# Order of zeroing stores, place of weight preparation and a merged stage boundary in an attention and expert kernel

## The edit

The zeroing stores move from the fill steps, two in each and ahead of the loads, to steps 0 to 11 of attention 0, one in each and after the loads. The first expert's weights are loaded at step 1 of attention 0 and split in eight parts in its steps 5 to 12. The last stage's weights are loaded at step 2 of attention 1 and prepared in its steps 7 to 14. Steps -4 to 2 of the last stage run inside steps 63 to 69 of attention 1, on every engine after that engine's attention work of the step; the stage's own `run_steps` starts at 3. For that, the last stage's step functions stand ahead of the attention loops, and its tiles no longer overlap the attention's.

```diff
-def run_steps(eng, count, lead, tail, warm, step, span=2):
+def run_steps(eng, count, lead, tail, warm, step, span=2, start=None):
...
-    for s in range(-lead, first):
+    for s in range(-lead if start is None else start, first):
...
+    LAST_WEIGHTS, LAST_SPLIT = 2, 7
+    F_AFTER = 67
+    FIRST_WEIGHTS, FIRST_SPLIT, SPLIT_PARTS = 1, 5, 8
...
 SyncE, fstep(s):
+                    if s.known and s.off < B + TAIL[1] - F_AFTER:
+                        sp.wait_ge(y1["x1_stored"].of(b), y1["x1_stored"].at(b))
 SyncE, step(s):
-                    if n == 0 and s.known and s.off < ZERO_PARTS // 2 - LEAD:
-
-                        if s.off == -LEAD:
-                            sp.wait_ge(s_zero_tile, 1)
-                        for part in (2 * (s.off + LEAD), 2 * (s.off + LEAD) + 1):
-                            sp.dma_start(slots_tiles[:, part * zero_part:(part + 1) * zero_part, :],
-                                         zeros[:].unsqueeze(1).to_broadcast([P, zero_part, D])).then_inc(s_zeroed, 16)
-                    if s.known and s.off == B - LEAD:
-
-                        if n == 0:
-                            weights(At(0, 0))
-                        else:
-                            layer1_weights()
+                    if n == 0 and s.known and s.off == FIRST_WEIGHTS:
+                        weights(At(0, 0))
+                    if n == 1 and s.known and s.off == LAST_WEIGHTS:
+                        layer1_weights()
...
+                    if n == 0 and s.known and 0 <= s.off < ZERO_PARTS:
+                        sp.wait_ge(s_zero_tile, 1)
+                        part = s.off
+                        sp.dma_start(slots_tiles[:, part * zero_part:(part + 1) * zero_part, :],
+                                     zeros[:].unsqueeze(1).to_broadcast([P, zero_part, D])).then_inc(s_zeroed, 16)
+                    if n == 1 and s.known and s.off >= F_AFTER - 4:
+                        fstep(At(0, s.off - F_AFTER))
...
 every engine:
-            run_steps(sp, B, 4, 5, 11, fstep, SPAN)
+            run_steps(sp, B, 4, 5, 11, fstep, SPAN, start=B + TAIL[1] - F_AFTER)
...
 ScalarE, at the end of step(s):
+                    if n == 0 and s.known and FIRST_SPLIT <= s.off < FIRST_SPLIT + SPLIT_PARTS:
+                        k = s.off - FIRST_SPLIT
+                        cols = slice(k * 4096 // SPLIT_PARTS, (k + 1) * 4096 // SPLIT_PARTS)
+                        act.wait_ge(z["w_came"].of(At(0, 0)), z["w_came"].at(At(0, 0)))
+                        nc.scalar.activation(w_hl[:, 0, 0, cols], w_raw[:, cols], ACT.Copy)\
+                            .then_inc(s_first_hi if k < SPLIT_PARTS - 1 else z["wh_done"].sem, 1)
+                    if n == 1 and s.known and s.off == LAST_SPLIT + 2:
+                        act.wait_ge(s_fset2, 2)
+                        nc.scalar.activation(w1_hi[:, 0], w1f[:, 0], ACT.Copy).then_inc(s_fset, 1)
...
 TensorE, in fstep(s) and at the end of step(s):
+                    else:
+                        pe.wait_ge(y1["x1_done"].of(At(0, B - 1)), y1["x1_done"].at(At(0, B - 1)))
+                    if n == 1 and s.known and s.off == F_AFTER - 1:
+                        pe.wait_ge(s_fset, 5)
+                        pe.wait_ge(s_fset2, 15)
+                        pe.wait_ge(y["exp_done"].of(At(0, B - 1)), y["exp_done"].at(At(0, B - 1)))
+                    if n == 1 and s.known and s.off >= F_AFTER - 4:
+                        fstep(At(0, s.off - F_AFTER))
...
-            pe.wait_ge(y1["x1_done"].of(At(0, B - 1)), y1["x1_done"].at(At(0, B - 1)))
-            pe.wait_ge(s_fset, 4)
-            pe.wait_ge(s_fset2, 13)
...
 VectorE, at the end of step(s):
+                        lo = nc.vector.tensor_tensor(w_hl[:, 0, 1, cols], w_raw[:, cols], w_hl[:, 0, 0, cols], ALU.subtract)
...
+                    if n == 1 and s.known and s.off == LAST_SPLIT + 3:
+                        dve.wait_ge(s_fset, 3)
+                        nc.vector.tensor_tensor(w1_lo[:, 0], w1f[:, 0], w1_hi[:, 0], ALU.subtract).then_inc(s_fset2, 1)
...
-                    split_weights(At(0, 0))
                     turned(At(0, 0))
...
-            dve.wait_ge(s_fw, 16 * 11)
-            nc.vector.tensor_tensor(w1f[:], w1f[:], w1_first[:], ALU.subtract).then_inc(s_fset2, 1)
-            nc.vector.tensor_tensor(gw_in[:], gw_in[:], gw_first[:], ALU.subtract).then_inc(s_fset2, 1)
...
-            nc.vector.tensor_tensor(w1_lo[:], w1f[:], w1_hi[:], ALU.subtract).then_inc(s_fset2, 1)
```

More of the change, by code:

```diff
@@ L93, in at @@
         return b.ring(len(self.sems), 16 * self.per, self.base + 16 * self.per)
-def run_steps(eng, count, lead, tail, warm, step, span=2):
+def run_steps(eng, count, lead, tail, warm, step, span=2, start=None):
     if span is None:
-        for s in range(-lead, count + tail):
+        for s in range(-lead if start is None else start, count + tail):
             step(At(0, s, 8))
@@ L295, in flamingo_gated @@
         phase.close()
+        z1 = psb("z1", [P, 2, E1, D])
+        a_t = psb("a_t", [P, 2, E1, C, P])
+        k_st = psb("k_st", [P, E1, 6])
+        k_mv = psb("k_mv", [P, E1, 2])
+        k_rs = psb("k_rs", [P, 2, E1])
+        k_rw = psb("k_rw", [P, E1])
+        u2g = psb("u2g", [P, E1, D])
+        u2s = psb("u2s", [P, 2, D])
+        u2t = psb("u2t", [P, D])
+        rest = psb("rest", [P, 2, D])
+        mixed = psb("mixed", [P, 2, D])
+        x4 = psb("x4", [P, 2, D])
+        late = 4096 + 4 * E1 * 6 // 4 + E1 * 2 + 2 * E1 + E1 + 4 * D + 2 * D + D + 2 * D + 2 * D + 2 * D
+        psb("gap1", [P, ATTENTION_WORDS - late])
+        w1f = psb("w1f", [P, C, E1, D])
+        w1_hi = psb("w1_hi", [P, C, E1, D], F32R)
+        w1_lo = psb("w1_lo", [P, C, E1, D], F32R)
+        w2f = psb("w2f", [P, E1, C, D])
+        gw_in = psb("gw_in", [P, C, E1])
+        gw_hl = psb("gw_hl", [P, C, 2, E1], F32R)
+        w1_first = psb("w1_first", [P, C, E1, D])
+        gw_first = psb("gw_first", [P, C, E1])
+        b2_raw = psb("b2_raw", [2, E1, D])
+        b2_hi = psb("b2_hi", [2, E1, D], F32R)
+        b2_lo = psb("b2_lo", [2, E1, D])
+        b2_hl = psb("b2_hl", [P, E1, D], F32R)
+        ones2 = psb("ones2", [P, P], F32R)
+        g1_in = psb("g1_in", [P, E1, C])
+        be1_in = psb("be1_in", [P, E1, C])
+        g2_in = psb("g2_in", [P, E1, D])
+        be2_in = psb("be2_in", [P, D])
         x3 = psb("x3", [P, 8, D])
@@ L403, in flamingo_gated @@
         s_fw = sem("s_fw")
+        s_first_hi = sem("s_first_hi")
         s_fset = sem("s_fset")
@@ L460, in attention_weights, with fstep @@
                     sp.dma_start(dst[:], src[n]).then_inc(s_w[n], 16)
+            def fstep(s):
+                b = s + 4
+                if b.within(B):
+                    if (b - 8).begun:
+                        sp.wait_ge(f["summed"].of(b - 8), f["summed"].at(b - 8))
+                    if s.known and s.off < B + TAIL[1] - F_AFTER:
+                        sp.wait_ge(y1["x1_stored"].of(b), y1["x1_stored"].at(b))
+                    sp.dma_start(x3[:, b.off % 8, :], row(x3_d, b)).then_inc(f["x3_came"].of(b), 16)
+                b = s - 4
+                if b.within(B):
+                    sp.wait_ge(f["mix"].of(b), f["mix"].at(b))
+                    sp.dma_start(row(out, b), x4[:, b.parity, :]).then_inc(f["x4_stored"].of(b), 16)
             for n in range(2):
@@ L711, in _ @@
-            pool.wait_ge(s_fset2, 13)
-            run_steps(pool, B, 4, 4, 11, fstep, SPAN)
+            run_steps(pool, B, 4, 4, 11, fstep, SPAN, start=B + TAIL[1] - F_AFTER)
         @block.scalar
@@ L721, in _, with fstep @@
             nc.scalar.activation(bp_g[:], bp_g[:], ACT.Copy, scale=g_t[:, 0:1]).then_inc(s_bias, 1)
+            def fstep(s):
+                b = s + 1
+                if b.within(B):
+                    act.wait_ge(f["rstd"].of(b), f["rstd"].at(b))
+                    if (b - 8).begun:
+                        act.wait_ge(f["mixed_done"].of(b - 8), f["mixed_done"].at(b - 8))
+                    nc.scalar.activation(xf[:, b.off % 8, 0:D], x3[:, b.off % 8, :], ACT.Identity, scale=frs[:, 1:2], bias=frs[:, 3:4])\
+                        .then_inc(f["xf_done"].sem, 1)
+                    act.wait_ge(f["x_turned"].of(b), f["x_turned"].at(b))
+                    if (b - 2).begun:
+                        act.wait_ge(f["gates_done"].of(b - 2), f["gates_done"].at(b - 2))
+                    nc.scalar.activation(xft_hi[:, b.parity].rearrange("p c k -> p (c k)"), ps[:, 0, 0:D], ACT.Copy)\
+                        .then_inc(f["x_hi_done"].sem, 1)
+                b = s
+                if b.within(B):
+                    act.wait_ge(f["h_rstd"].of(b), f["h_rstd"].at(b))
+                    if (b - 2).begun:
+                        act.wait_ge(f["z_turned"].of(b - 2), f["z_turned"].at(b - 2))
+                    for e in range(E1):
+                        nc.scalar.activation(z1[:, b.parity, e, :], ps[:, 2 + e // 2, (e % 2) * D:(e % 2 + 1) * D], ACT.Identity,
```

(139 more changed lines are left out.)

524 lines of the change are left out of this document (181 added, 343 removed).

## The program it belongs to

```python
x = x + tanh(g_xattn[0]) * L0_xattn(layernorm(x), ctx)        # W_qkv, W_proj, b_proj; 16 heads of 16
x = x + tanh(g_ffn[0])   * L0_ffn(layernorm(x))               # top-1 of 8 experts, gelu
x = x + tanh(g_xattn[1]) * L1_xattn(layernorm(x), ctx, ctx)   # wq, wk, wv, wo
x = x + tanh(g_ffn[1])   * L1_ffn(layernorm(x))               # top-2 of 4 experts, all computed

def L0_ffn(x):                       # capacity C = ceil(1.5 * N / 8)
    chosen_e, chosen_p = argmax(softmax(x @ router_w.T)), max(...)
    pos = place of the token in its expert's queue; kept = pos < C
    buf = zeros((E, C, D)).at[chosen_e, pos_c].add(x * kept)
    h = gelu(buf @ w1 + b1); eo = h @ w2 + b2
    return eo[chosen_e, pos_c] * (chosen_p * kept)

def L1_ffn(x):
    topk_scores, topk_idx = top_k(x @ gate_W + gate_b, 2); weights = softmax(topk_scores)
    expert = layernorm(relu(layernorm(x @ W1 + b1) * g1 + be1) @ W2 + b2) * g2 + be2
    return sum(weights * expert_out[topk_idx]) + x
```

## The kernel as it stood

| what | value |
|---|---|
| time, median of 3 runs | 2356.29 us (2355.44 to 2358.41) |
| profiled execution, its own time | 2359.46 us |
| span of the profiled execution | 2357.7 us |
| busy: TensorE / VectorE / ScalarE / GpSimd | 2199.6 / 1744.6 / 1193.6 / 1228.8 us |
| chain that ended last | TensorE 73%, VectorE 9%, GpSimd 8%, issue 4% |
| 0 to 25 us: TensorE busy, moved | 2.33 us, 307 GB/s |
| 25 to 50 us: TensorE busy, moved | 14.38 us, 308 GB/s |
| 60 to 80 us: TensorE busy | 19.54 of 20 us |
| ScalarE scales the bias, after its load | 8.86 us from the start |
| 610 to 630 us: TensorE busy, granted clock | 1.74 us, 0.50 |
| 1300 to 1340 us: TensorE, VectorE busy | 40.00, 32.31 of 40 us |
| 1700 to 1710, 1710 to 1720, 1720 to 1730 us: TensorE busy | 0.00, 5.33, 6.37 us |
| the same: granted clock | 0.64, 0.50, 0.67 |
| 1750 to 1770 us: TensorE busy | 19.36 of 20 us |

### Its profile

The page is one execution under the profiler, slowest core; times in us unless marked ns, Lnnn a source line. Parts: engine busy times, 40 slices in busy tenths (PEclk is TensorE's granted clock), DMA queues, the critical chain, the costliest instruction groups (busy, mean ns, idle before and its releaser), DMA issues.

```text
span 2357.7 us, 55177 instructions
## 1 busy us (share of the span) xinstructions
PE 2199.6 (93%) x18512; PEld 1816.8 (77%) x18512; DVE 1744.6 (74%) x4727; ACT 1193.6 (51%) x2389; POOL 1228.8 (52%) x2200
## 2 busy tenths in 40 slices
PE   4999999999599999999969999999789999999997
PEld 3887787787488888888858888888667777777775
DVE  2788888888456666575558877878668888888885
ACT  2655555555333332333336666666556656666663
POOL 2666776776300000000056666666258888888886
PEclk9999999999799999999979999999989999999998
DMA  8112122112212222221122222222200000000000
GB/s 265 44 60 64 57 62 64 57 62 89 110 36 92 87 80 92 74 91 38 45 70 68 69 72 71 67 67 91 93 12 28 28 28 27 27 28 31 27 23 17
DMA packets 125388, 148.06 MB, mean 63 GB/s; under 512 B 13834, under 2 KB 117522, under 8 KB 122772
## 3 DMA queue, kind: packets, MB, share of 16 engines
q1 hardware_dynamic: 119060, 128.84, 17.0%
q0 software_dynamic: 6144, 16.79, 2.2%
HBM read 86.86 MB, written 58.72 MB: 62 GB/s over the span
## 4 chain that ended last, share of the span: by engine, by line
PE 73%; DVE 9%; POOL 8%; issue 4%; ACT 2%; SPq 2%; DMA 1%; POOLq 0%; ACTq 0%; DVEq 0%
PE ps L1095 11%; PE ps L974 10%; PE ps L1109 8%; PE ps L959 5%; PE ps L1039 5%; PE ps L913 4%; PE ps L1111 4%; PE ps L1058 4%; PE ps L1177 4%; DVE u2g L1481 3%; PE ps L1006 3%; PE ps L930 2%; PE ps L1132 2%; PE ps L907 2%; DVE h_st L1450 2%
## 5 line engine op out<-in xcount | busy, mean ns | idle before, releaser
L1229 DVE TENSOR_REDUCE nmax<-ps 128x16 f32<-128x2048 f32 x128 | 293.3, 2291 | 62.0 <-PE ps L930 61.9
L826 ACT ACTIVATE hid<-ps,b_in 128x512 f32<-128x512 f32 x192 | 132.5, 690 | 361.6 <-PE ps L1095 338.7
L592 POOL COPY slot_in<-slot_all 128x1 int32 (+1 forms) x64 | 11.4, 178 | 567.6 <-DMA eo_d<-eo 567.6
L784 ACT ACTIVATE prob_t<-ps 128x2048 f32<-128x2048 f32 x128 | 240.5, 1879 | 76.9 <-PE ps L913 76.9
L1109 PE MATMUL ps<-w_hl,hid_hi 128*128 128x512 f32 x768 | 269.5, 396 | 0.0
L1095 PE MATMUL ps<-xgt_hi,w_hl 128*128 128x512 f32 x768 | 243.8, 394 | 1.5 <-DVE xgt_lo L1382 1.5
L1177 PE MATMUL ps<-w2f,a_t 128*128 128x256 f32 x1024 | 244.2, 382 | 0.0
L1177 PEld LDWEIGHTS ps<-w2f,a_t 128*128 128x128 f32 x1024 | 196.3, 192 | 27.7
L1111 PE MATMUL ps<-w_hl,hid_lo 128*128 128x256 f32 x768 | 212.9, 277 | 0.0
L863 ACT ACTIVATE z<-ps,h_rs 128x256 f32<-128x256 f32 x256 | 123.7, 563 | 165.4 <-POOL h_rs L696 165.4
L566 POOL TENSOR_TENSOR km_r<-qk,cst 128x512 fp32r<-128x512 f32 x128 | 133.4, 1042 | 130.1 <-ACT qk L774 130.0
(11 more groups left out here) (196 smaller groups left out, 6038.5 us busy)
## 6 DMA issues: line engine op xcount, KB each, us to landing
c_t<-in_ctx_in_dram SPq DMA_DIRECT2D x128, 128.0 KB, 2.1
x_d<-x SPq DMA_DIRECT2D x128, 128.0 KB, 2.1
w_raw<-in_w_dram SPq DMA_DIRECT2D x16, 1024.0 KB, 7.9
slots_d<-zeros SPq DMA_DIRECT2D x12, 1024.0 KB, 9.3
xg<-slots_d SPq DMA_DIRECT2D x24, 512.0 KB, 4.7
eo_d<-eo SPq DMA_DIRECT2D x24, 512.0 KB, 3.2
x_in<-in_x_dram SPq DMA_DIRECT2D x64, 128.0 KB, 2.1
x_in<-x_d SPq DMA_DIRECT2D x64, 128.0 KB, 2.3
```

Source lines behind the costliest of these rows:

```text
L784: nc.scalar.activation(prob_t[:].rearrange("p a k -> p (a k)"), scores.rearrange("p a k -> p (a k)"), ACT.Exp, scale=SOFT).then_inc(y["exp ...
L826: nc.scalar.activation(hid[:, fc % 2, :], ps[:, 4 + fc % 2, 0:G], ACT.Gelu, bias=b1_in[:, e.parity, fc:fc + 1]).then_inc(z["hid_done"].sem, 1)
L1229: nc.vector.tensor_reduce(nmax[:, b.parity, :, 0:4], scores.rearrange("p a (r k) -> p a r k", k=P), AX_X, ALU.max, negate=True).then_inc(y ...
```

## Measured

Change in run time: -1.6%.

The changed kernel takes 2318.99 us (median of 4 runs, 2316.76 to 2324.26) against 2357.35 us before (4 runs, 2355.44 to 2359.9): 38.4 us less, a ratio of 0.984 with a 95% interval of 0.9818 to 0.9861. The forecast was 2317 us, from 2303 to 2334.

What follows compares the result with a forecast made beforehand. TensorE was taken to bound every stage in its middle, so gains come only where it starves: 19 + 3.9 + 18 - 2 = 39 us, giving 2317 us, range 2303 to 2334.

Steps and rivals of the forecast that it cites:

- the last boundary: Between second attention and last stage: the merge removes nearly all of a 15.8 us gap plus slow products; booked 18 us.
- the opening: Start of the kernel: with zeroing stores behind the loads, first row and key projection come earlier; booked 19 us.
- the first expert's split: End of first attention: removing VectorE's 4.42 us split shortens the 4.86 us scatter issue beside it, saving about 3.9 us.
- the sum of 39: Whole kernel: 19 for the start, 3.9 for the split, 18 before the last stage, less 2 for added VectorE work.
- the losses: Both attentions: weight preparation adds about 6 and 9 us to VectorE, but TensorE paces, so 2 us charged.
- the 18.4 forecast: Opening: first row 10.5 us earlier, at about 9.5, and the key projection's 7.9 us wait gone; 18.4 us together.
- The expert's 2 MB: Opening: early expert weights ahead of the third context tile take 7 us, ending about when that tile is wanted anyway.
- 2 to 4 us of slow products: Last stage's start: first TensorE product group takes 5.14 us against 2.77 once running; the merge should remove 2 to 4.
- The 2 us booked for a longer attention tail: End of second attention: last-stage chains merged into it lengthen its tail by perhaps 2 us.
- The added work costs 2 us, on VectorE: Opening steps of both attentions: preparation adds about 6 and 9 us to VectorE, 81% busy there; 2 us charged.
- The strongest case for slower: Preparation in chains TensorE waits for, and merged steps stalling both pipelines, eat all gains: 2365 us; chance of slower 0.02.

Runs made afterwards that it cites:

- the kernel with the added pass: Changed kernel plus one unused VectorE subtraction of 128x4096 elements after the first attention's tail, where the expert's split had been; 2322.07 us in one run.

## Review

### Why the prediction was right, and where its terms were off

The forecast was a faster kernel by 39 us, and it is faster by 38.4. The main cause is that TensorE no longer starves at the start and at the last boundary (its idle time fell by 33.1 us between the two traces, and 9.6 us more went because its matmuls ran faster): with the zeroing stores alone put back ahead of the loads the kernel took 2346.54 us, 27.5 more than with the change (some 6 of them because the expert's early weights then add to the queue: the third score maximum came 6.4 us later than before the change), and with the merged steps alone taken out 2328.73 us, 9.7 more. In the two traces, 42.7 us apart, the opening gives 22.6 us, the first expert's split 3.9, the start of the experts 0.6 and the last boundary 20.3; the two attentions take back 2.6 and 2.1. That the sum of 39 fell within 1 us of the medians is in part luck: against the traces the opening was booked 3.6 us too low and the boundary 2.3, the losses 2.7, and the traces themselves lie 4.3 us further apart than the medians.

- **The loads stand behind the stores, and moving the stores brings the first row to about 9.5 us and the opening 19 us forward.** Right in mechanism, low in size. The row came at 10.9 us instead of 20.0 and the key projection at 16.1 instead of 33.3, which is 17.2 us against the 18.4 forecast. A term was missing from the sum: TensorE's own speed after a wait. The next steps of the kernel before waited for hardly any tile (0.44 us), but their matmuls were slow, 2.08 us for a group of eight that took 1.06 in the changed kernel, and so the third score maximum came 22.6 us earlier. The durations are those of the two clock levels: with two stores behind the loads of each early step instead of ahead, such a group took 1.16 us at a granted clock of 1.00 just before TensorE waited 7.88 us for a tile, and the next, of the same shape, took 2.08 us at 0.50. In the first 50 us of the kernel before the column reads 1.00 even beside groups of 2.08 us, so there the slow level is inferred from the durations. By the end of the first attention 20.0 were left. With the stores in the same early steps as before the change, but behind each step's loads, the kernel still took 21.7 us more than the changed one: it is the megabytes ahead of a load that cost.
- **The expert's 2 MB are there about when the third context tile is wanted.** In the changed kernel TensorE does not wait for that tile. With the stores ahead again the same 2 MB make it wait 8.23 us and put the third score maximum 6.4 us later than before the change. The early load is free here only together with the moved stores.
- **Taking VectorE's split away gives back the long scatter issue, 3.9 us.** Right. From the first of the last eight scatters to the first expert's load it is 11.55 us instead of 15.43. A single VectorE subtraction of the same size in that place makes it 14.99 us; a maximum over as many elements, equally long but with one input and one element of output per partition, leaves it at 11.57. So it is not the length of the pass; the second input is the likely reason, but the short output was not separated from it. The page "SBUF — State Buffer" of the Trainium skill, section "Who interferes with whom", says that a VectorE instruction with two SBUF inputs contends with a GpSimd instruction that reads SBUF; this trace agrees if the scatter issue, whose row indices lie in SBUF, is taken as such a reader. The same section infers that a `tensor_tensor` leaves descriptor generation alone; here, for indirect transfers, the measurement decides: an issue of 4.41 to 4.86 us beside it instead of 0.97.
- **The merge removes nearly all of the 15.8 us gap before the last stage and 2 to 4 us of slow products, 18 us in all.** Right, 2 us low: the changed kernel was 22.4 us ahead at the last attention row and 42.7 at the end, by 20.3 more. The first product group runs with the last attention row and takes 2.81 instead of 5.14 us. Up to the fourth group 19.3 us went, 15.2 of them idle time and 4.1 slow products, the top of the 2 to 4 forecast. The 2 us booked for a longer attention tail were not needed: from the last score maximum to the last row it took 17.1 us, and 17.0 before. With the merged steps alone taken out, 7.6 of the 19.3 us remained, so these come from the early preparation and 11.7 from the merge on top of it. The preparation's own chain was 10.4 us long, but without it the store of the last row, a load and the statistics took its place: with the preparation early and no merge the first group still started 8.9 us after the last row, at the low clock (5.50 us for it, granted clock 0.50).
- **The added work costs 2 us, on VectorE.** VectorE's part was below that, and two other losses were not in the sum (the second is the next point). How much earlier the changed kernel reached a score maximum, its lead, fell by 0.4 us over the steps with the eight split parts, and in attention 1 by 0.8 (22.9 to 22.1) while the last stage's weights were prepared, for a while by 1.5. But the two attentions lost 4.7 us together. In attention 1 the first 1.6 of 2.1 us (24.5 to 22.9) were lost before any preparation ran, to transfers: the last stage's 3.6 MB are issued from 1169.97 us on, half a microsecond after the issue of the second gather of expert outputs began. The gathers are issued by GpSimd on a queue of their own, and from 1169 to 1176 us the 16 DMA engines were 92% busy, against 62% in the matching 7 us before the change (1193.5 to 1200.5). The gathered row could be used 6.8 us after the start of that issue instead of 4.3. VectorE's wait for the second gather, before and after:

```profile
1198.27 0.48 DVE L1314 SCALAR_TENSOR_TENSOR rows<-y_in,wgt_all,x_in 128x256 f32<-128x256 f32 x1 [0.21 <-DMA y_in<-eo_d,slot_in]
```

```profile
1176.25 0.48 DVE L1429 SCALAR_TENSOR_TENSOR rows<-y_in,wgt_all,x_in 128x256 f32<-128x256 f32 x1 [2.52 <-DMA y_in<-eo_d,slot_in]
```

  No run moved the load of the 3.6 MB alone, so this rests on the two traces.
- **What the sum leaves open.** In attention 0 the lead fell from 22.6 to 20.0 us. Only 0.4 of that had gone by the sixteenth score maximum; later the lead went back and forth between 21.9 and 20.0, and the stage ended on the low side. Kernels with the same code there ended it 2.7 us apart, so this is not shown to be a cost of the change.
- **The strongest case for slower, stalls in the merged steps and the preparation eating all gains (2365 us),** did not happen. In the 37 us before the last attention row TensorE was busy 34.1 us with the merged steps and 33.8 without them, and the tail kept its length: the early steps of the new stage are mostly loads, statistics and transposes, and they fitted in beside it.

### What to carry to other kernels

Ask of each load in the opening how many megabytes stand ahead of it in its queue, and move bulk stores behind the steps that fill the pipeline; count the slow matmuls after a wait as well as the wait. A bulk load moved early is not free by itself: here 2 MB cost nothing with the stores out of the way and some 6 us behind them. At a boundary between two pipelined stages, taking the longest chain away uncovers the next (here 15.8 us became 8.9); starting the second stage's fill inside the first one's tail removed that too, and the restart at low clock with it. Keep long VectorE passes like this subtraction, with two SBUF inputs, away from the moment in which GpSimd's scatters or gathers are what everybody waits for.

### What the runs showed of the hardware that was not expected

- Length is not what holds up GpSimd's scatter issue: beside a VectorE subtraction of 4.43 us one issue took 4.41 us, beside a maximum of 4.42 us all took 0.97 or 0.98. The maximum has one input instead of two and writes one element per partition instead of 4096.
- After a wait of 7.88 us for a tile a group of eight matmuls took 2.08 us at a granted clock of 0.50, where a group of the same shape just before the wait had taken 1.16 us at 1.00. In the opening of the kernel before groups also took 2.08 us, but the granted clock reads 1.00 there; durations are the safer evidence in an opening.
- The granted clock of TensorE also dipped inside a stage, with the engine equally busy in both kernels: between 80 and 100 us, with TensorE busy 18.63 us in both, it was 0.91 in the kernel with the added pass and 1.00 in the changed kernel, whose code there is the same. From there the first kernel was 1.1 us behind at the eleventh score maximum. The first row is the kernel with the added pass, the second the changed one:

```profile
80.00:100.00 20.00, 18.63 (x211) 15.27 (x211) 16.56 (x34) 11.42 (x23) 10.51 (x17) 0.91 0.46 152
```

```profile
80.00:100.00 20.00, 18.63 (x228) 15.48 (x227) 17.57 (x36) 12.06 (x25) 11.19 (x18) 1.00 0.53 172
```

  The dip lies between 90 and 100 us; it shows after TensorE had been busy for only 3.63 of the 5 us from 90 to 95 us, in both kernels alike: the clock from 95 to 100 us was 0.75 in the one and 1.00 in the other. What set it off was not tried. It does not explain why the changed kernel's four runs lie 7.5 us apart: the mean granted clock was 0.981 in the run of 2316.76 us and also in that of 2324.26 us.
